# Self-attention scores as 64x64 tiles with a bf16 mask product, one key expansion, a gated sum on GpSimd and a gate bias as a product

## The edit

The self scores get their mask from a separate product of a bf16 identity and a bf16 mask of 64 rows, and the scores themselves are products over 64 rows, added to it; the two halves are now issued one behind the other. All 128 rows of the keys are expanded by one GpSimd instruction, and ScalarE copies keys and queries whole, at the end of the turn. The sum of `x` and the gated context moves from VectorE to GpSimd, ahead of the expansion; its factor 0.5 goes into the weights `gw`. The bias of the gate is added by a product of two rows (its high and low part) instead of by VectorE.

```diff
-        bgate_bc = sb("bgate_bc", D)
+        bias2, ones2 = sb("bias2", D, F32R, 2), sb("ones2", P, F32R, 2)
...
-        kT = sb("kT", D, F32, HR)
-        qself, kself = two(sb, "qself", D), two(sb, "kself", 2 * HALF)
+        kT = sb("kT", D)
+        qself, kself = sb("qself", D), sb("kself", 2 * HALF)
+        ident_b, mask_b = sb("ident_b", SEQ, BF16), sb("mask_b", HALF, BF16)
...
+            def fuse(j, p):
+                pool.wait_ge(gmc_done, j + 1)
+                after(pool, x1_done, j)
+                after(pool, ss0_done, j)
+                gp.tensor_tensor(fused[:, :], gmc[:, :], xin[p][:, :], ALU.add).then_inc(fused_done, 1)
...
             def expand_self(j, p):
-                after(pool, s_sc[0], j)
+                after(pool, s_sc[1], j)
                 pool.wait_ge(kT_copied, j + 1)
-                r = slice(0, HR)
-                gp.tensor_tensor(kself[0][r, :].rearrange("p (g h k) -> p g h k", g=4, h=HQ),
-                                 kT[:, :].rearrange("p (g k) -> p g k", g=4).unsqueeze(2).to_broadcast([HR, 4, HQ, SEQ]),
-                                 cst[r, CONST["head_self"]].unsqueeze(1).unsqueeze(3).to_broadcast([HR, 4, HQ, SEQ]),
-                                 ALU.mult).then_inc(kexp_done[0], 1)
+                gp.tensor_tensor(kself[:, :].rearrange("p (g h k) -> p g h k", g=4, h=HQ),
+                                 kT[:, :].rearrange("p (g k) -> p g k", g=4).unsqueeze(2).to_broadcast([P, 4, HQ, SEQ]),
+                                 cst[:, CONST["head_self"]].unsqueeze(1).unsqueeze(3).to_broadcast([P, 4, HQ, SEQ]),
+                                 ALU.mult).then_inc(kexp_done, 1)
...
             def body(do):
...
                 do(rstd_h1, 2)
+                do(fuse, 0)
                 do(expand_self, 1)
...
-            sc.activation(gw_hi[:, 0:D], wmT, ACT.Copy)
+            sc.activation(gw_hi[:, 0:D], wmT, ACT.Copy, scale=0.5)
...
             def tanh(j, p):
-                act.wait_ge(zb_done, j + 1)
-                sc.activation(th[:, :], zb[:, :], ACT.Tanh, scale=0.5).then_inc(th_done, 1)
+                act.wait_ge(mz_ready, j + 1)
+                sc.activation(th[:, :], B[2][:, D:2 * D], ACT.Tanh, scale=0.5).then_inc(th_done, 1)
...
             def copy_kT(j, p):
-                copy(kT[:, :], B[5][0:HR, D:2 * D], qkT_ready, j + 1, kT_copied)
-
-            def expand_upper(j, p):
-                act.wait_ge(qkT_ready, j + 1)
-                r = slice(HR, P)
-                for h in range(HQ):
-                    c = CONST["head_self"].start + h
-                    last = sc.activation(kself[1][r, :].rearrange("p (g h k) -> p g h k", g=4, h=HQ)[:, :, h, :],
-                                         B[5][r, D:2 * D].rearrange("p (g k) -> p g k", g=4), ACT.Copy, scale=cst[r, c:c + 1])
-                last.then_inc(kexp_done[1], 1)
+                copy(kT[:, :], B[5][:, D:2 * D], qkT_ready, j + 1, kT_copied)
 
             def copy_qT(j, p):
-                act.wait_ge(qkT_ready, j + 1)
-                for h in range(2):
-                    r = slice(h * HR, (h + 1) * HR)
-                    last = sc.activation(qself[h][r, :], B[5][r, 0:D], ACT.Copy)
-                last.then_inc(qT_copied, 1)
+                copy(qself[:, :], B[5][:, 0:D], qkT_ready, j + 1, qT_copied)
...
             def body(do):
-                do(expand_upper, 2)
                 do(copy_cv, 2)
-                do(copy_qT, 2)
                 do(square_fused, 1)
...
                 do(tanh, 0)
                 do(copy_kT, 1)
+                do(copy_qT, 1)
...
-            def add_bias(j, p):
-                dve.wait_ge(mz_ready, j + 1)
-                ve.tensor_tensor(zb[:, :], B[2][:, D:2 * D], bgate_bc[:, :], ALU.add).then_inc(zb_done, 1)
-
             def gate_context(j, p):
                 dve.wait_ge(th_done, j + 1)
+                after(dve, fused_done, j)
                 ve.scalar_tensor_tensor(gmc[:, :], th[:, :], 1.0, B[2][:, 0:D], ALU.add, ALU.mult).then_inc(gmc_done, 1)
-
-            def fuse(j, p):
-                dve.wait_ge(gmc_done, j + 1)
-                ve.scalar_tensor_tensor(fused[:, :], gmc[:, :], 0.5, xin[p][:, :], ALU.mult, ALU.add).then_inc(fused_done, 1)
...
             def gate_x(j, p):
...
-                       lambda: pe.wait_ge(xlo_done, j + 1))
+                       lambda: pe.wait_ge(xlo_done, j + 1), end=False)
...
+                te.matmul(B[2][:, D:2 * D], ones2[:, :], bias2[:, :], start=False, stop=False, skip_group_check=True)
...
                     pe.wait_ge(qT_copied, j + 1)
-                    pe.wait_ge(kexp_done[h], j + 1)
+                    pe.wait_ge(kexp_done, j + 1)
...
+                    pe.sem_inc(s_passed, 1)
+                    r = slice(h * HR, (h + 1) * HR)
+                    for b in range(2):
+                        te.matmul(B[3 + h][64 * b:64 * b + 64, :], ident_b[r, :], mask_b[r, :], start=True, stop=False, skip_group_check=True)
                     for c in range(KT):
                         for b in range(2):
-                            last = te.matmul(B[3 + h][64 * b:64 * b + 64, c * QUART:(c + 1) * QUART], qself[h][:, c * P + 64 * b:c * P + 64 * b + 64],
-                                             kself[h][:, (2 * c + b) * QUART:(2 * c + b + 1) * QUART], start=True, stop=True)
+                            last = te.matmul(B[3 + h][64 * b:64 * b + 64, c * QUART:(c + 1) * QUART], qself[r, c * P + 64 * b:c * P + 64 * b + 64],
+                                             kself[r, (2 * c + b) * QUART:(2 * c + b + 1) * QUART], start=False, stop=True, skip_group_check=True)
...
             def body(do):
                 do(scores_self(0), 2)
+                do(scores_self(1), 2)
                 do(flip_probs2(0), 3)
                 do(flip_x1, 1)
-                do(scores_self(1), 2)
                 do(flip_probs2(1), 3)
```

More of the change, by code:

```diff
@@ L115, in build @@
         achi, aclo = sb("achi", P, F32R), sb("aclo", P, F32R)
-        zb, th, gmc, fused = sb("zb", D), sb("th", D), sb("gmc", D), sb("fused", D)
+        th, gmc, fused = sb("th", D), sb("gmc", D), sb("fused", D)
         junk, junk2 = sb("junk", D), sb("junk2", D)
@@ L140, in build @@
         h1 = two(sb, "h1", D)
+        bias_raw, bias_lo = junk2[0:1, :], x1hi[0:1, :]
         ss2, v2 = sb("ss2", 1), sb("v2", 1)
@@ L160, in build @@
         hid = sb("hid", FT * P)
-        g = [kself[0][:, n * D:(n + 1) * D] for n in range(2)]
-        gw = kself[0][:, 2 * D:3 * D]
+        g = [kself[:, n * D:(n + 1) * D] for n in range(2)]
+        gw = kself[:, 2 * D:3 * D]
         res = [probs[:, n * D:(n + 1) * D] for n in range(2)]
@@ L191, in build @@
         s_hi = sem("hi_split")
+        bias_split = sem("bias_split")
         s_pe_set = sem("setup_product")
@@ L196, in build @@
         (xW_ready, xW_copied, s0_ready, nmax0_done, p0_done, rs0_done, p0n_done,
-         p0T_ready, p0T_copied, acT_ready, achi_done, aclo_done, mz_ready, zb_done, th_done,
+         p0T_ready, p0T_copied, acT_ready, achi_done, aclo_done, mz_ready, th_done,
          gmc_done, fused_done, ss0_done, v0_done, rstd0_done, x1_done, ss1_done, v1_done, rstd1_done,
@@ L202, in build @@
              "rs0_done", "p0n_done", "p0T_ready", "p0T_copied", "acT_ready", "achi_done", "aclo_done", "mz_ready",
-             "zb_done", "th_done", "gmc_done", "fused_done", "ss0_done", "v0_done",
+             "th_done", "gmc_done", "fused_done", "ss0_done", "v0_done",
              "rstd0_done", "x1_done", "ss1_done", "v1_done", "rstd1_done", "x1T_ready", "x1hi_done",
@@ L214, in build @@
              "ss2_done", "v2_done", "rstd2_done"))
-        kexp_done, s_sc, mx_done, sub_done, p_done, pT_ready, pT_copied = (two(sem, n) for n in (
-            "kexp_done", "scores_ready", "mx_done", "sub_done", "p_done", "pT_ready", "pT_copied"))
+        kexp_done = sem("kexp_done")
+        s_sc, mx_done, sub_done, p_done, pT_ready, pT_copied = (two(sem, n) for n in (
+            "scores_ready", "mx_done", "sub_done", "p_done", "pT_ready", "pT_copied"))
         (h1T_ready, h1T_copied, cqT_ready, cqT_copied, kexp2_done, pv2_ready, rden2_done, catt_done,
@@ L220, in build @@
              "catt_done", "cattT_ready", "catthi_done", "cattlo_done", "cd_ready", "h2_done"))
-        s_passed = sem("cross_operands_passed")
+        s_passed = sem("score_operands_passed")
         s_sc2, mx2_done, sub2_done, p2_done, p2T_ready, p2T_copied = (two(sem, n) for n in (
@@ L307, in _ @@
                 sp.dma_start(dst[:, :], a[name]).then_inc(s_vec, 16)
-            for dst, name in ((bgate_bc, "b_gate"), (normw_bc, "norm_w"), (wpost_bc, "ln_post_attn_w")):
+            sp.dma_start(bias_raw, a["b_gate"].unsqueeze(0)).then_inc(s_vec, 16)
+            for dst, name in ((normw_bc, "norm_w"), (wpost_bc, "ln_post_attn_w")):
                 sp.dma_start(dst[:, :], a[name].partition_broadcast(P)).then_inc(s_vec, 16)
@@ L315, in _ @@
```

(34 more changed lines are left out.)

## What the kernel has to compute

```python
# layer 0
scores = einsum(x, memory_proj) / sqrt(256);  memory_context = softmax(scores) @ memory_proj
gate  = sigmoid(concat(x, memory_context) @ W_gate + b_gate)
x     = rmsnorm(x + gate * memory_context) * norm_w
# layer 1: 16 heads of 16; vm chooses the expert of a token
q, k, v = split(where(vm, n(x) @ v_qkv, n(x) @ l_qkv));  q, k = rotary(q), rotary(k)
s   = where(causal, (q / sqrt(16)) @ k.T, float_min)
ctx = softmax(s) @ v
h   = x + where(vm, ctx @ v_dense, ctx @ l_dense)
h   = h + cross_attention(n(h) @ cq_w, ctx_1024 @ ckv_w) @ cdense_w      # 16 heads of 8
h   = h + where(vm, mlp_v(n(h)), mlp_l(n(h)))
```

## The kernel as it stood

| quantity | value |
|---|---|
| time, median of 3 | 957.61 us (957.14 to 960.48) |
| span of the profiled execution | 956.2 us |
| busy PE, DVE, ACT, POOL | 90%, 73%, 58%, 50% |
| the same in the window 150 to 640 us | 458.8, 421.8, 339.9, 244.9 us of 490 |
| granted TensorE clock in that window | 1.00 (2.4 GHz) |
| chain that ended last, by engine | PE 74%, ACT 17%, DVE 3%, issue 3% |
| chain, by line | L1078 39%, L1085 15%, L1215 7%, L596 5%, L1062 4%, L1199 4%, L604 2% |

### Its profile

One profiled execution on the slowest core, in us unless ns is written; L12 is line 12 of the kernel. 1 busy time (PEld: TensorE's weight loads), 2 busy tenths in 40 slices (PEclk: granted clock), 3 DMA queues, 4 the chain that ended last, 5 costly groups with the idle time before them and its releaser, 6 DMA issues.

```text
span 956.2 us, 22703 instructions
## 1 busy us (share of the span) xinstructions
PE 860.9 (90%) x7103; PEld 691.0 (72%) x7104; DVE 695.9 (73%) x1490; ACT 558.1 (58%) x1586; POOL 479.3 (50%) x1009
## 2 busy tenths in 40 slices
PE   3599999899999899999999999999849999999994
PEld 3466776667776667777667777666629999999994
DVE  5588888888888888888888888888524454545452
ACT  3466667776666777666777666777523343434341
POOL 3244555444554444554544555544524666666662
PEclk9799999999999999999999999999959999999998
DMA  6000101000001100001100001100000011111110
GB/s 210 24 23 28 30 28 55 28 28 28 28 28 52 31 28 28 28 28 46 37 28 28 28 28 42 41 28 6 7 23 28 30 44 37 40 37 40 38 39 17
DMA packets 29607, 33.98 MB, mean 36 GB/s; under 512 B 5423, under 2 KB 26992, under 8 KB 29584
## 3 DMA queue, kind: packets, MB, share of 16 engines
q1 hardware_dynamic: 25360, 25.14, 8.7%
q0 software_dynamic: 4224, 8.56, 2.9%
HBM read 25.27 MB, written 8.55 MB: 35 GB/s over the span
## 4 chain that ended last, share of the span: by engine, by line
PE 74%; ACT 17%; DVE 3%; issue 3%; DMA 1%; POOL 0%; ACTq 0%; SPq 0%; POOLq 0%; DVEq 0%
PE bank L1078 39%; PE bank L1085 15%; PE bank L1215 7%; ACT kself L596 5%; PE bank L1062 4%; PE bank L1199 4%; ACT qself L604 2%; ACT vbd L618 2%; PE bank L1141 2%; ACT probs L651 2%; ACT junk L547 1%; PE bank L1123 1%; ACT cqT L542 1%; ACT th L566 1%; PE bank L1183 1%
## 5 line engine op out<-in xcount | busy, mean ns | idle before, releaser
L385 POOL TENSOR_TENSOR v<-ss,eps 128x1 f32<-128x1 f32 x129 | 24.2, 187 | 301.9 <-ACT junk L547 295.6
L1199 PE MATMUL bank<-kself,qself 128*64 128x256 f32 x512 | 70.4, 396 | 34.5 <-ACT qself L604 34.5
L1085 PE MATMUL bank<-cst,probs 128*128 128x128 f32 x512 | 83.9, 287 | 11.2 <-ACT probs L651 11.0
L839 DVE TENSOR_TENSOR bank<-bank,mx 128x512 f32<-128x512 f32 x128 | 89.5, 700 | 4.4
L837 DVE TENSOR_REDUCE mx<-bank 128x8 f32<-128x512 f32 x128 | 87.3, 682 | 7.3 <-PE bank L1263 5.1
L1078 PE MATMUL bank<-mlp_hi,dense_hi 128*128 x264 | 87.5, 335 | 1.5 <-DVE dense_lo L1022 1.1
L1078 PE MATMUL bank<-qkv_hi,x1hi 128*128 128x512 f32 x192 | 86.2, 449 | 0.0
L1085 PEld LDWEIGHTS bank<-cst,probs 128*128 128x128 f32 x512 | 56.5, 143 | 40.3 <-ACT probs L651 26.8
L1078 PE MATMUL bank<-mlp_lo,dense_hi 128*128 x264 | 84.2, 321 | 0.0
L379 POOL TENSOR_TENSOR tick<-nhalf 1x1 f32<-1x1 f32 x261 | 48.0, 184 | 64.4 <-DVE probs L1028 42.1
L582 ACT ACTIVATE l_part<-bank,scal 128x256 f32<-128x256 f32 x96 | 45.7, 476 | 54.3 <-PE bank L1078 54.3
(11 more groups left out here) (214 smaller groups left out, 2569.7 us busy)
## 6 DMA issues: line engine op xcount, KB each, us to landing
xcT<-in_xcT SPq DMA_DIRECT2D x32, 192.0 KB, 2.4
mlp_raw<-in_mlp_w SPq DMA_DIRECT2D x32, 134.0 KB, 2.2
xin<-in_x SPq DMA_DIRECT2D x32, 128.0 KB, 2.1
h_rows<-h SPq DMA_DIRECT2D x32, 128.0 KB, 2.0
cin<-in_ctx SPq DMA_DIRECT2D x32, 64.0 KB, 2.4
mlp_lo<-in_qkv_w SPq DMA_DIRECT2D x2, 768.0 KB, 8.7
mlp_lo<-in_l_w SPq DMA_DIRECT2D x1, 640.0 KB, 5.4
kself<-h_rows,gi POOLq DMA_INDIRECT x33, 2.9
```

The costliest lines, as they stand in the source:

```text
L839: ve.tensor_tensor(s3, s3, ms.unsqueeze(2).to_broadcast([P, HH, SEQ]), ALU.subtract).then_inc(done[h], 1)
L1085: last = te.transpose(dst[:, t * P:(t + 1) * P], src[:, t * P:(t + 1) * P], ident)
L1199: last = te.matmul(B[3 + h][64 * b:64 * b + 64, c * QUART:(c + 1) * QUART], qself[h][:, c * P + 64 * b:c * P + 64 * b + 64], kself[h][:, ( ...
```

## On the chip

Change in run time: -1.5%.

The changed kernel takes 943.9 us (median of 4, 942.6 to 944.6) beside 957.5 of the kernel before: ratio 0.9848, 95% interval 0.9829 to 0.9867, so 1.5% faster. The profiled execution has a span of 942.7 us.

A forecast was written before the change was run, and what follows sets the result against it. TensorE sets most of each attention turn but idles near its boundary; GpSimd then gates the scores. Gains of 0.3 and 0.3 less 0.12, about 0.5 us over 32 turns, save 16 us: 941 us, range 927 to 956.

The forecast's parts named there:

- The start of the self scores: Turn's boundary: scores wait for GpSimd's sum (0.54 to 0.98 us) and 2.15 us expansion, starting 0 to 0.5 us earlier; 0.3 expected.
- The steps behind the scores: The 2.09 us sum leaves VectorE, so cross-score shift, later shifts and exponentials move up; 0.3 us a turn expected.
- The products of the scores: Self-score pairs on TensorE stay about as long: separate tiles overlap, but each half needs its own tile twice; mask adds little.
- The bias product: Gate's bias added on TensorE: costs 0.12 us a turn, priced as one of three gate products.
- The sum: Total of the terms: 0.3 + 0.3 - 0.12, about 0.5 us a turn, 16 us over 32 turns.
- The way to a slower end: GpSimd's sum takes 1 us or more, expansion stretched: scores 0.3 us later each turn, about 970 us; slower chance 0.10.

## Review

### Why the prediction was right, and where it was off

The forecast was 941 us in a range of 927 to 956; measured were 943.9. Its frame held: TensorE idles at the boundary of each turn because ScalarE and VectorE are late there, a shorter boundary is worth its length 32 times, and the MLP stage does not change. A turn was put at 20.4 us and took 20.56 before the change, which matters little. But three of its terms were off, in opposite directions.

The main cause: at a turn's boundary ScalarE lost four expansions of keys (1.56 us) and VectorE a sum that took 2.09 us because GpSimd's expansion ran beside it, and the two halves of the self scores now overlap on TensorE. Together they shorten the boundary by 0.98 us in one kind of turn and about 0.7 in the other. The changed kernel with the sum alone put back on VectorE took 959.1 us, with 1.56 us of useless work put back on ScalarE 967.9, with only the order of the two score halves put back 959.9, all beside 957 to 958 of the kernel before. Undoing any one of them costs 15 to 24 us, more than the net gain of 13.6. But that gain is what is left after the bias product took 12 us back: without this product the kernel took 931.7 us, 25.6 less than before, and beside that the three losses of 15, 24 and 16 us come to 55. So they don't add up, and the traces show why: in each of the three kernels the two halves of the scores hardly overlap any more. They took 1.46 us to the next product in the changed kernel, 2.22 with the sum on VectorE and 2.25 with ScalarE loaded, because the second half waits for a copy that ScalarE makes only behind the square of the sum, and 2.40 in the kernel that issues them apart. Of the 16 us of this last kernel about 9 are a loss of 0.3 us in each ordinary turn; its traced execution has 3 us more from three long turns, in which a VectorE instruction was held up by GpSimd, and was itself 5 us faster than the median, so the rest is open. The move of the query copy to the end of the turn and the bf16 mask were not tested alone.

The start of the self scores. It was said that GpSimd would become what they wait for, and that they would start 0 to 0.5 us sooner, not the 2 us that ScalarE is relieved of. They start 0.47 us sooner in one kind of turn and about 0.2 in the other. The sum on GpSimd took 0.72 us, between the bounds of 0.54 and 0.98, and the expansion of 128 rows 1.89 instead of the 2.15 that was taken from the cross expansion. This step was right.

The steps behind the scores. VectorE's shift of the cross scores was to start sooner by the length of the sum, and 0.3 us of that were to arrive. It starts 3.01 us behind the first product of the gated context instead of 4.55: 1.5 us sooner and not the whole 2.09, since VectorE now idles 0.53 us for TensorE's cross scores. Behind the start of the self scores another 0.5 us are gained until the keys' projection. The step was right in kind, and its size was too small.

The products of the scores. They were to stay about as long, because each half needs its own tiles twice. That step failed: with masks, both halves take 1.46 us, where put apart they take 1.20 each. The second half's mask products start 0.26 us behind the first half's. This is part of why the gain behind the scores was undersized: the kernel that issues the halves apart, with everything else as changed, lost 0.3 us in each ordinary turn.

The bias product. It was put at 0.12 us a turn, as one of three gate products, and costs 0.46. This is the term that was mis-sized. The row it was read from shows three products of the cross-attention's output and not the gate's, but that is not the error: the six gate products take 0.71 us, 0.12 each as well. Both have weights of 128 rows, the bias product of 2. A run with the product over 128 rows, 126 of them zeros, took 934.4 us and its turns 0.33 us less; one with the bias on VectorE again took 931.7, 0.43 less. The product over 2 rows stands between products of 128-row weights: it starts 0.33 us behind the pair ahead of it instead of 0.24, and what follows starts 0.31 us behind it instead of 0.11. The Trainium skill, TensorEngine Tiling (Array Packing), Key Properties, says that changing the tiling mode drains TensorE. If weights of 2 rows between weights of 128 count as such a change, which no run here shows directly, the change there and back costs beyond the product. The traces are in line with that: 0.34 of the 0.46 us go when the product has 128 rows.

The sum. Predicted were 0.3 + 0.3 - 0.12, about 0.5 us a turn and 16 us. The turns became 0.37 us shorter (20.56 to 20.19), 12.6 us between the first and the last of them. The two sides were larger than predicted, some 0.85 us gained on average and 0.46 given back, and the errors nearly cancel. The range held, and the number was near partly by luck.

The way to a slower end, that GpSimd's sum takes 1 us or more and VectorE's traffic stretches the expansion, did not come: while GpSimd adds (0.72 us) and expands, VectorE works on tiles with one input in PSUM, and the expansion took 1.89 or 1.90 us in every turn of every kernel measured.

### What to carry to other kernels

Look for instructions whose time does not fit their size: a VectorE sum of 256 columns in 2.09 us beside others of 0.42 was here a wait for GpSimd, and moving it to GpSimd's own list (0.72 us) frees VectorE for what others wait for. An idle engine at a boundary can be held by several chains at once; here relief of ScalarE, relief of VectorE and the order of the score products each had to be present, and undoing one took the overlap of the products with it. A small product was not priced by its columns here: where its weights have far fewer rows than its neighbours', try padding them, or leave the addition on an engine that has slack.

### What the runs showed of the hardware

A VectorE instruction with two SBUF inputs and a GpSimd expansion that overlap did not share here, and the later one waited: the sum took 2.09 to 2.11 us when it started 0.06 to 0.09 us behind the expansion (1.89). In the kernel that issues the score halves apart, a VectorE subtraction and GpSimd's cross expansion went both ways, 0.41 and 2.15 us or 2.21 and 1.90, with 1.0 us of TensorE's time as the price of the second way. VectorE's start is recorded 0.02 to 0.04 us ahead either way; in the changed kernel, the 29 meetings in which it is 0.11 to 0.12 us ahead all went the first way. The Trainium skill, SBUF — State Buffer, Who interferes with whom, has the rule: a VectorE instruction with two SBUF inputs contends with a GpSimd instruction that reads SBUF, and "Issue order, not op shape, decides who blocks." The rows of the sum agree; for the subtraction the recorded starts lie too close to show the order. Two releases that lie so close make the length of single turns (20.4 or 21.6 us) hard to predict.

The expansion of 1024 columns takes 1.89 us on GpSimd over 64 partitions as over 128; the other 64 partitions cost nothing.

Weights of 2 rows between weights of 128 rows cost TensorE 0.34 us more than the same product padded to 128 rows. Two groups of 64x64 products, on rows 0 to 63 and 64 to 127, took 1.46 us one behind the other and ready together, and 2.40 apart. By the records the second group's first products start 0.26 us behind the first group's, ahead of six products of the first group that stand before them in the program.
